# Another order of first loads and preparation tasks in a cross-attention, self-attention and expert block

### What does this kernel compute?

```python
def reference(x, ctx, mask, Wq, Wk, Wv, Wo, ...):        # x 2x128x256, ctx 2x2048x128, mask 2x2048
    q = (layernorm(x) @ Wq)                              # 16 heads of 128
    k, v = repeat(ctx @ Wk, 2), repeat(ctx @ Wv, 2)      # 8 groups of 128
    s = where(mask, q k^T / sqrt(128), -inf)
    x = x + nan_to_num(softmax(s)) v @ Wo
    x = x + self_attention(layernorm(x), w_qkv, w_out, q_gain)   # causal, 16 heads, rope
    x = x + experts(layernorm(x), router, gate_up, down)         # 8 experts, top 2
    return x
```

### What was edited?

Wk's two halves go first on ScalarE's queue; on SyncE's the order is x, half of batch 0's ctx, the first quarter of Wq, the other half, the rest of Wq, the mask, batch 1's ctx, Wv, the six small tensors, Wo. The copies of the transposed Wk go to ScalarE. In the list the first ctx task comes before hT, and q 0 before ctx 2 and ctx 3. VectorE makes the mask's bias behind qp 3 and the mask's maximum over keys ("attend") behind qp 5; both stood behind ctx 3.

```diff
-        prep = [("wkT", 0), ("wkT", 1), ("hT", 0), ("ctx", 0), ("ctx", 1), ("ctx", 2), ("ctx", 3),
-                ("q", 0), ("q", 1), ("qp", 0), ("q", 2), ("qp", 1), ("q", 3), ("qp", 2), ("q", 4), ("qp", 3),
+        prep = [("wkT", 0), ("wkT", 1), ("ctx", 0), ("hT", 0), ("ctx", 1), ("q", 0), ("ctx", 2), ("ctx", 3),
+                ("q", 1), ("qp", 0), ("q", 2), ("qp", 1), ("q", 3), ("qp", 2), ("q", 4), ("qp", 3),
                 ("q", 5), ("ctx", 4), ("qp", 4), ("q", 6), ("ctx", 5), ("qp", 5), ("q", 7), ("ctx", 6), ("qp", 6),
                 ("ctx", 7), ("qp", 7), ("wvT", 0), ("wvT", 1), ("small", 0)]
-        on_act = {"q", "wvT"}
+        on_act = {"q", "wvT", "wkT"}
...
         def _(sp):
...
             sp.dma_start(xt[:, :, :], x.rearrange("b t d -> t b d")).then_inc(x_in, 16)
-            half = G * P // 2
-            sp.dma_start(wk_s[:, 0:half], Wk[:, 0:half]).then_inc(wk_in[0], 16)
-            sp.dma_start(wk_s[:, half:2 * half], Wk[:, half:2 * half]).then_inc(wk_in[1], 16)
...
+            sp.dma_start(ctx_s[:, 0:KB // 2, :], ctx_v[:, 0, 0:KB // 2]).then_inc(ctx_in[0], 16)
+            wq_part(0)
+            sp.dma_start(ctx_s[:, KB // 2:KB, :], ctx_v[:, 0, KB // 2:KB]).then_inc(ctx_in[1], 16)
+            for i in range(1, 4):
+                wq_part(i)
+            sp.dma_start(mask_u8[:, :, :].rearrange("p b n -> p (b n)"), mask.rearrange("b n -> (b n)").partition_broadcast(P))\
+                .then_inc(mask_in, 16)
+            sp.dma_start(ctx_s[:, KB:2 * KB, :], ctx_v[:, 1]).then_inc(ctx_in[2], 16)
             sp.dma_start(wv_s[:, :], Wv).then_inc(wv_in, 16)
+            sp.dma_start(gu_bias[:, :], gate_up_bias).then_inc(small_in, 16)
...
         def _(act):
-            act.dma_start(mask_u8[:, :, :].rearrange("p b n -> p (b n)"), mask.rearrange("b n -> (b n)").partition_broadcast(P)).then_inc(mask_in, 16)
-            act.dma_start(gu_bias[:, :], gate_up_bias).then_inc(small_in, 16)
...
+            half = G * P // 2
+            act.dma_start(wk_s[:, 0:half], Wk[:, 0:half]).then_inc(wk_in[0], 16)
+            act.dma_start(wk_s[:, half:2 * half], Wk[:, half:2 * half]).then_inc(wk_in[1], 16)
...
-                    if n == 3:
-                        dve.wait_ge(mask_in, 16)
-                        dve.tensor_scalar(mask_bias[:, :, :], mask_u8[:, :, :], 1.0, MASKED, ALU.subtract, ALU.mult).then_inc(mask_ready, 1)
-                        dve.tensor_reduce(attend[:, :], mask_u8[:, :, :], AX.X, ALU.max).then_inc(mask_ready, 1)
                     continue
...
                     last.then_inc(prep_dve, 1)
+                    if n == 3:
+                        dve.wait_ge(mask_in, 16)
+                        dve.tensor_scalar(mask_bias[:, :, :], mask_u8[:, :, :], 1.0, MASKED, ALU.subtract, ALU.mult).then_inc(mask_ready, 1)
+                    if n == 5:
+                        dve.tensor_reduce(attend[:, :], mask_u8[:, :, :], AX.X, ALU.max).then_inc(mask_ready, 1)
                     continue
```

More of the change, by code:

```diff
@@ L773, in _ @@
         def _(sp):
-            sp.dma_start(xt[:, :, :], x.rearrange("b t d -> t b d")).then_inc(x_in, 16)
-            half = G * P // 2
-            sp.dma_start(wk_s[:, 0:half], Wk[:, 0:half]).then_inc(wk_in[0], 16)
-            sp.dma_start(wk_s[:, half:2 * half], Wk[:, half:2 * half]).then_inc(wk_in[1], 16)
[L778 to L788, removed]
@@ L789, in _, with wq_part @@
-            sp.dma_start(wv_s[:, :], Wv).then_inc(wv_in, 16)
+            ctx_v = ctx.rearrange("b (k p) d -> p b k d", p=P)
+            wq_v = Wq.rearrange("(c p) n -> p c n", p=P)
+            w = H * P // 4
+            def wq_part(i):
+                sp.dma_start(wq_s[:, :, i * w:(i + 1) * w], wq_v[:, :, i * w:(i + 1) * w]).then_inc(wq_in[i], 16)
+            sp.dma_start(xt[:, :, :], x.rearrange("b t d -> t b d")).then_inc(x_in, 16)
+            sp.dma_start(ctx_s[:, 0:KB // 2, :], ctx_v[:, 0, 0:KB // 2]).then_inc(ctx_in[0], 16)
@@ L790, in _ @@
+            sp.dma_start(gu_bias[:, :], gate_up_bias).then_inc(small_in, 16)
+            sp.dma_start(router_s[:, :], router_w).then_inc(small_in, 16)
+            sp.dma_start(router_bb[:, :], router_b.partition_broadcast(P)).then_inc(small_in, 16)
+            sp.dma_start(gain_b[:, :], q_gain.partition_broadcast(P)).then_inc(small_in, 16)
+            sp.dma_start(rope_s[:, :, :], rope).then_inc(small_in, 16)
+            sp.dma_start(down_b[:, :], down_bias).then_inc(small_in, 16)
             sp.dma_start(wo_s[:, :, :], Wo.rearrange("(h p) n -> p h n", p=P)).then_inc(wo_in, 16)
@@ L1059, in _ @@
                     o_ = qT[:, n % 2, :]
-                elif kind == "wvT":
-                    o_ = wvT[:, 4 * n:4 * n + 4, :].rearrange("p g c -> p (g c)")
+                elif kind in ("wkT", "wvT"):
+                    o_ = (wkT if kind == "wkT" else wvT)[:, 4 * n:4 * n + 4, :].rearrange("p g c -> p (g c)")
                 act.activation(o_, bk, ACT.Copy).then_inc(prep_act, 1)
@@ L1134, in _ @@
                     continue
-                if kind == "wkT":
-                    o_ = wkT[:, 4 * n:4 * n + 4, :].rearrange("p g c -> p (g c)")
-                elif kind == "hT":
+                if kind == "hT":
                     o_ = hT0[:, :, :].rearrange("p c t -> p (c t)")
```

### What did one profiled run look like?

One profiled execution on the slowest core, in us unless ns is written; L12 is line 12 of the kernel. 1 busy time (PEld: TensorE's weight loads), 2 busy tenths in 40 slices (PEclk: granted clock), 3 DMA queues, 4 the chain that ended last, 5 costly groups with the idle time before them and its releaser, 6 DMA issues.

```text
span 386.6 us, 7076 instructions
## 1 busy us (share of the span) xinstructions
PE 368.6 (95%) x2436; PEld 323.2 (84%) x2436; DVE 275.6 (71%) x781; ACT 219.0 (57%) x479; POOL 56.9 (15%) x107
## 2 busy tenths in 40 slices
PE   2899989999999999999999999999999999989995
PEld 1777869999998989889898898888898997877994
DVE  3865557777777787878785976866578756794864
ACT  1535466556665666566655564776555754474542
POOL 2534011011010110110202220335000001200000
PEclk9999999999999999999999999999999999989999
DMA  7990620000000000000000000000000019100000
GB/s 223 346 305 2 217 85 0 2 0 3 0 0 0 0 0 0 0 2 1 3 0 2 1 3 0 2 0 3 2 0 3 0 33 335 70 1 2 1 15 14
DMA packets 12300, 16.15 MB, mean 42 GB/s; under 512 B 984, under 2 KB 7912, under 8 KB 12272
## 3 DMA queue, kind: packets, MB, share of 16 engines
q1 hardware_dynamic: 11360, 14.94, 11.8%
q10 hardware_dynamic: 912, 0.85, 0.7%
HBM read 15.53 MB, written 0.26 MB: 41 GB/s over the span
## 4 chain that ended last, share of the span: by engine, by line
PE 87%; DVE 5%; DMA 2%; ACT 2%; issue 1%; SPq 1%; POOL 0%; DVEq 0%
PE ps L994 14%; PE ps L974 8%; PE ps L1008 7%; PE ps L1009 7%; PE ps L1010 7%; PE ps L975 7%; PE ps L976 7%; PE ps L749 7%; PE ps L915 4%; PE ps L1019 4%; PE ps L765 3%; DMA wq_s<-in_L_xattn_Wq_dram 2%; PE ps L679 2%; PE ps L705 2%; PE ps L951 2%; PE ps L923 2%
## 5 line engine op out<-in xcount | busy, mean ns | idle before, releaser
L1193 DVE TENSOR_TENSOR pT_lo<-ps,pT_hi 128x512 fp32r<-128x512 f32 x128 | 88.5, 691 | 64.7 <-ACT pT_hi L1079 61.7
L1079 ACT ACTIVATE pT_hi<-ps 128x512 fp32r<-128x512 f32 x128 | 76.4, 597 | 99.7 <-PE ps L994 94.7
L1008 PE MATMUL ps<-pT_hi,ctx_hi 128*128 128x256 f32 x256 | 82.4, 322 | 0.0
L994 PEld LDWEIGHTS ps<-ident,probs 128*128 128x128 f32 x512 | 63.3, 140 | 17.1 <-ACT probs L1089 0.8
L994 PE MATMUL ps<-ident,probs 128*128 128x128 f32 x512 | 76.8, 272 | 0.7 <-ACT probs L1089 0.7
L1199 DVE CUSTOM_DVE_ANT_0 scores<-ps,mask_bias,row_max 128x512 f32<-128x512 f32 x96 | 71.3, 743 | 4.9 <-PE ps L976 4.8
L1089 ACT ACTIVATE probs<-scores,neg_max 128x1024 f32<-128x1024 f32 x64 | 73.1, 1143 | 0.1
L1010 PE MATMUL ps<-pT_hi,ctx_lo 128*128 128x256 f32 x256 | 71.9, 281 | 0.0
L1009 PE MATMUL ps<-pT_lo,ctx_hi 128*128 128x256 f32 x256 | 71.9, 281 | 0.0
L974 PE MATMUL ps<-ctxT_hi,qs_hi 128*128 128x512 f32 x128 | 57.5, 449 | 1.6 <-DVE row_max L1199 1.4
L975 PE MATMUL ps<-ctxT_lo,qs_hi 128*128 128x512 f32 x128 | 50.5, 394 | 0.0
(11 more groups left out here) (158 smaller groups left out, 490.5 us busy)
## 6 DMA issues: line engine op xcount, KB each, us to landing
gu_b<-_L_ffn_gate_up_proj_dram SPq DMA_DIRECT2D x5, 512.0 KB, 8.1
wq_s<-in_L_xattn_Wq_dram SPq DMA_DIRECT2D x4, 512.0 KB, 7.9
wo_s<-in_L_xattn_Wo_dram SPq DMA_DIRECT2D x1, 2048.0 KB, 10.9
gu_a<-_L_ffn_gate_up_proj_dram SPq DMA_DIRECT2D x3, 512.0 KB, 4.8
down_b__105<-in_L_ffn_down_proj_dram SPq DMA_DIRECT2D x6, 256.0 KB, 6.7
ctx_s<-in_ctx_dram SPq DMA_DIRECT2D x2, 512.0 KB, 8.6
w_qkv_s<-in_L_attn_w_qkv_dram SPq DMA_DIRECT2D x1, 768.0 KB, 4.3
mask_u<-in_mask_BxS_bf_dram ACTq DMA_DIRECT2D x1, 512.0 KB, 5.5
```

What stands on the lines that cost most here:

```text
L994: mm = pe.transpose(bank(4 + t % 2)[:, j * P:(j + 1) * P], probs[:, (a - d) % 2, h, kb * P:(kb + 1) * P], ident[:, :])
L1008: pe.matmul(u_bank, ch, hi, start=(kb == 0), stop=False)
L1079: act.activation(pT_hi[:, t % 4, :], bank(4 + t % 2), ACT.Copy).then_inc(hi_ready, 1)
L1193: dve.tensor_tensor(pT_lo[:, t % 4, :], bank(4 + t % 2), pT_hi[:, t % 4, :].bitcast(f32), ALU.subtract).then_inc(lo_ready, 1)
```

### What were the times without the change?

| | |
|---|---|
| median of 3 runs | 387.62 us (387.43 to 387.71) |
| the profiled execution, its own time by its span | 386.6 us |
| TensorE busy (PE) | 368.6 us, 95% |
| VectorE busy (DVE) | 275.6 us, 71% |
| ScalarE busy (ACT) | 219.0 us, 57% |
| share of TensorE in the chain that ended last | 87% |
| first score matmuls in that chain | from 37.73 us |
| granted clock, all stretches between 6 and 50.2 us | 1.00 |
| DMA rate from 8.00 to 15.20 us | 307 to 393 GB/s |
| x: issue at 0.81 us, to landing | 5.7 us |

### Did it help?

New time over old: 1.0069, so slower.

The kernel after the change takes 390.86 us (median of 12 executions, 388.46 to 394.22), the kernel before 387.77 us beside it: a ratio of 1.0069 (95% interval 1.0042 to 1.0097), slower by about 2.7 us (the two medians as they stand are 3.1 us apart). The profiled execution took 392.82 us, with a span of 391.0 us against 386.6 us. The executions after the change spread over 5.8 us, and the spread is itself part of the answer.

The account below looks back on a forecast made before the run. TensorE was taken to bound the stage from 13.34 us and the loop; its 1.25 us gain was outweighed by 1.9 us of idling for late banks, so the loop starts 0.6 us later: 387.62 + 0.6, about 388.2 us, range 387.1 to 389.4.

Parts of the forecast that it names:

- the later start: At the score loop: start near 38.3 us after 1.9 us of idle TensorE, 0.6 us later than before.
- The first q task: In the preparation: starts at 11.35 us, 2.1 us earlier, with the hT path (transposes, copy) last to be ready.
- TensorE was to finish its preparation 1.25 us earlier: End of preparation: two ctx tasks of 0.44 us follow the first q task, so TensorE finishes near 36.4 us.
- The late reduction: On VectorE behind qp 5: 4.41 us, ending between 35.7 and 36.3 us, with about 2.0 us of work after it.
- the two tasks named: Ahead of the score loop: qp 6 and ctx 7, whose banks the loop needs before it can start.
- The loop is bound by TensorE: Score loop to the end: the 0.6 us later start stays, 387.62 + 0.6, about 388.2 us.
- a late load: Head of the kernel: ctx 0 lands as late as before, hT waits behind it; time near 389.5 us.
- its two alternatives: Early x and ctx 0 or no wait for late banks: 386.4 us; ctx 0 as late as before: near 389.5 us.

### Why was the prediction wrong: the later start was seen, the clock behind it was not priced?

The main cause, outright: the change moved the mask's reduction (4.41 us on VectorE) behind the sixth folded query, so the last PSUM banks that the score loop needs are emptied late and TensorE idles for 2.12 us. In the traced execution, and by the times in most others, the clock then falls to half, and about 6 us of the loop's matmuls run at half. With that one instruction moved back to an early place, and all else of the change kept, the kernel took 386.68 us; with that one instruction moved late in the kernel before, it took 390.60 us against 387.71 us. That its ratio, 1.0067, is so near the whole change's 1.0069 is chance: the start was 2.2 us later there and 1.5 us later after the change, and more of the loop ran at half the clock after the change.

**The first q task (the first product of the normalized x with Wq) was put at 11.35 us, 2.1 us earlier: nearly right.** It started at 11.99 us against 13.48 us. The prediction did not say how it came to 11.35: ctx 0's subtraction and the copy of hT, 0.69 us each and one behind the other from 10.53 us on, come to 11.91. Wq was no longer what it waited for; it waited for the copy of hT. That stood behind the subtraction of the first ctx task, which stood behind ScalarE's copy of Wk's second half, whose load landed only at 7.8 us. The traces of three kernels with these same loads have this task start at 11.00, 11.53 and 11.99 us, so 1 us of it differs from execution to execution.

**TensorE was to finish its preparation 1.25 us earlier: too much.** It finished at 37.1 us in the profiled execution, about 0.6 us earlier than before; 0.64 us of the miss is the later q task. With the reduction early and the new order of loads and tasks kept, the loop itself began at 36.33 us in the trace, 1.3 us earlier, and the kernel was 1.1 us faster than before: the gain of the new order is real, and nearly the full size of it was there to be had.

**The late reduction was to hold the banks and the loop to start 0.6 us later, near 38.3 us: right in mechanism, somewhat small.** What ended the wait was VectorE's subtraction for ctx 7, one of the two tasks named, and the idle time 2.1 us against 1.9 forecast. The start was 39.26 us; 0.64 us of the miss is the q task above, the rest is VectorE, which had to wait for ScalarE's ctx 5 until 31.62 us and so began the reduction at 32.89 us. Among executions whose mean granted clock over the span was 0.999 or more the change cost 0.9 us (388.51 against 387.63 us, from two and five executions), beside the 0.6 forecast.

**The loop is bound by TensorE, so the later start of 0.6 us was to stay to the end as it is, about 388.2 us: the step that failed.** It took the rate of the loop as given. The wait changed the rate: the granted clock went from 1.00 to 0.50 in the idle stretch, and the first two rounds of score and projection matmuls took 3.32 and 2.98 us instead of 1.75 and 1.56 us. That cost 3.0 us in the profiled execution, twice the later start. With TensorE kept busy through the same wait by 20 transposes whose results nothing uses, the loop still started late, at 38.88 us, but at clock 1.00, and the kernel took 389.50 us instead of 390.86 us. The range had no room for this: its upper end, 389.4 us, allowed for a late load only, and even the times that the prediction gave for its two alternatives, 386.4 and 389.5 us, lay outside it. The view by stretches of the kernel before did hold a warning: where TensorE was busy for 0.85 of 2 us, at 340 to 342 us, the clock stood at 0.87 and then at 0.50 (TensorE's busy time is the first after the comma, the clock the third from the end):

```profile
338.00:340.00 2.00, 1.97 (x14) 1.61 (x13) 1.93 (x19) 1.50 (x8) 0.00 (x0) 1.00 0.00 0
340.00:342.00 2.00, 0.85 (x5) 0.45 (x4) 1.93 (x16) 2.00 (x13) 0.00 (x0) 0.87 0.00 0
342.00:344.00 2.00, 2.00 (x11) 2.00 (x10) 1.90 (x15) 2.00 (x12) 0.00 (x0) 0.50 0.00 0
344.00:346.00 2.00, 2.00 (x15) 1.86 (x13) 1.83 (x10) 1.24 (x5) 0.00 (x0) 0.78 0.00 0
```

The warning was not a sure one. TensorE waits there for 1.15 us, for a result of VectorE. The same wait stands in all five traces. It was followed by a clock of 0.50 in those of the kernels before and after; in the other three, with the reduction early, with it moved late in the kernel before, and with the wait filled, the clock is 1.00 from 335 to 350 us.

The Trainium skill, page "TensorE: Matmul & The Clock Gate", section "What's actually happening", puts it that the throttled state is the default and that activity releases it, with two levels only. The stretches agree: the levels seen are 1.00 and 0.50, and values between are stretches with a change inside. For the slow matmuls at a kernel's start the same section says that their number varies from run to run. No run here shows that start apart. What varied here is something else, whether the clock falls in mid-kernel: 2 of 12 executions after the change had the mean clock of 1.000, ten had 0.986 to 0.996.

**How the loss splits.** Of the 3.1 us between the medians (390.86 and 387.71 us), about 0.9 us is the start, by the executions at full clock, and the remaining 2.2 us came with lower clocks. The kernel before has falls too, in 19 of 24 executions, but they cost it little: those have a median of 388.27 us against 387.63 us at full clock. After the change the like pair is 391.04 and 388.51 us. Its falls cost 2.5 us instead of 0.6. The mean clock alone does not tell this: with the same 0.996 eight executions before took 387.59 us in the median, no more than at full clock, and three after the change 390.26 to 391.01 us. The likely reason is that a fall now comes where TensorE has dense work behind it, as in the trace; where the falls lay in executions without a trace is not shown. Filling the wait gave back 1.4 us of the median. What is left above full clock, 389.50 against 388.80 us, is likely falls at other places, such as the one near 342 us: seven of the ten filled executions still had 0.991 to 0.995, and the traced one of the kernel before, whose only fall before its last microseconds is that one, has 0.995. But this was only argued, not isolated. Nor is it known why two executions after the change kept the full clock.

### What carries over to other kernels?

Work that is long and wanted late is not free on an engine that also empties the banks: put it where a backlog has time to drain, at least its own length plus the queue behind it ahead of the next join (here the place where TensorE needs the banks), or, which no run here tried, behind the join. Before a wait is opened on a TensorE that was busy without a gap, price it as the gap plus, in part of the executions, the matmuls behind it at half the clock. Then a short wait costs more than its length, and one that cannot be avoided may be cheaper filled.

### What did the runs show of the hardware?

- A wait of 2.12 us on TensorE was followed by a clock of 0.50 under about 6 us of matmuls after the change and about 3.4 us with the reduction moved late in the old kernel. In the first the clock fell within the wait, in the second 0.3 to 0.6 us after the matmuls had begun again. The matmuls of the projection took 1.71 us there and 0.86 us at 1.00. In 2 of 12 and 3 of 8 executions of these kernels the mean clock over the whole span was 1.000, so, if the wait stood in them as in the traces, it isn't followed by a fall each time. A wait of 1.15 us between 339 and 347 us was followed by a fall in two traces and by none in three.
- Work without a use kept the clock as well as work with one, in one trace: 20 transposes of the identity in 2.40 us, into a bank already emptied, and the clock stayed at 1.00 from 37 to 43 us.
- The reduction over 4096 uint8 elements per partition took 4.41 us and the bias from the same elements, in the other kind of instruction, 2.28 us (2.83 us in the kernel before, at another place). The Trainium skill, page "VectorE: DVE Perf Modes", section "The perf-mode tier table (the rule you actually need)", lists the reduction as having only the basic rate. For uint8 the trace agrees as far as it goes, with about 1.08 ns per element against 0.56 ns.
- The loads of Wk on a queue of their own, issued at 0.82 and 1.28 us, landed 2.8 us apart in one execution, 5.0 and 7.8 us, and about 2.0 and 2.4 us apart in two others, though each is 256 KB and nothing else was issued on that queue ahead of them. SyncE's loads were under way at the same time.
